# Two variance steps behind the second norm, the third a tick later, and the core's own image pairs at every eighth place

## What was changed

The first two variance steps, which stood in gap 1 (ahead of the second norm) and gap 2 of a round's first tick, both stand in gap 2 (behind the second norm). The third step, with the own pairs' extra subtraction, stood in gap 3 of that tick, ahead of `add_conv`; it stands in gap 1 of the next tick, behind `normalize` and ahead of `second_norm`. The own pairs are 4, 12, 20, ... 60 instead of 0 to 7; the images are mapped so that each core still keeps its 16.

```diff
+SPREAD = PAIRS // OWN_PAIRS
+OWN_AT = 4
...
+def is_own(pair):
+
+    return 0 <= pair < PAIRS and pair % SPREAD == OWN_AT
+
+
+def owns_before(pair):
+
+    return len(range(OWN_AT, max(pair, 0), SPREAD))
+
+
+def images_of(pair):
+
+    if is_own(pair):
+        return 0, 2 * owns_before(pair)
+    other = pair - owns_before(pair)
+    return 1 + other // OWN_PAIRS, 2 * (other % OWN_PAIRS)
...
-        self.own = self.pair < OWN_PAIRS
+        self.own = is_own(self.pair)
...
-                if p < OWN_PAIRS:
+                if is_own(p):
                     events.append((TPI * (p + 1) + LAG_CONV, store_x1, (p,)))
                     events.append((TPI * p + LAG_U, store_rstd, (p,)))
...
-                    if 0 <= n - 3 < OWN_PAIRS:
+                    if is_own(n - 3):
                         act.activation(msq[32:64, n % 3], sums[32:64, 0:TN], ACT.Square)
                         act.wait_ge(s_norm, (n - 1) * NSTEPS)
                         act.activation(newton[32:64, :], sums[64:96, 0:TN], ACT.Square)
-                    if OWN_PAIRS <= n - 1 < PAIRS:
+                    if n <= PAIRS and not is_own(n - 1):
                         act.activation(msq[32:64, (n + 2) % 3], sums[32:64, 0:TN], ACT.Square)
...
-                if at == (0, 1):
+                if at == (0, 2):
 
 
                     dve.wait_ge(s_msq, n)
                     at_least(dve, s_norm, (n - 2) * NSTEPS + 2)
                     dve.tensor_tensor(var[0:64, :], sums[64:128, 0:TN], msq[0:64, n % 3], ALU.subtract).then_inc(s_sub, 1)
-                elif at == (0, 2):
                     dve.wait_ge(s_sub, 2 * n - 1)
                     dve.tensor_tensor(var[32:64, :], sums[0:32, 0:TN], var[32:64, :], ALU.add).then_inc(s_sub, 1)
-                elif at == (0, 3):
+                elif at == (1, 1):
                     dve.wait_ge(s_sub, 2 * n)
-                    if 0 <= n - 3 < OWN_PAIRS:
+                    if is_own(n - 3):
                         dve.tensor_tensor(var[32:64, :], var[32:64, :], newton[32:64, :], ALU.subtract).then_inc(s_own_sub, 1)
-                        dve.wait_ge(s_own_sub, n - 2)
+                        dve.wait_ge(s_own_sub, owns_before(n - 2))
                     dve.tensor_scalar(var[0:64, :], var[0:64, :], 0.0, epsc[:, 0:1], ALU.max, ALU.add).then_inc(s_var, 1)
```

More of the change, by code:

```diff
@@ L106, in pairs_loaded, with roots_stored @@
     return len(range(pair % slots, pair + 1, slots)) - len(range(pair % slots, PIECED, slots))
+def is_own(pair):
[7 more added lines that the diff above has]
+    return 1 + other // OWN_PAIRS, 2 * (other % OWN_PAIRS)
+def roots_stored(kept, pairs):
+    return 32 * len([p for p in range(min(pairs, PAIRS)) if is_own(p) and (p + 3) % 2 == kept])
 class Step:
@@ L135, in pair_tokens @@
     def pair_tokens(blocks, pair):
-        first = 2 * (pair % OWN_PAIRS)
-        return blocks[pair // OWN_PAIRS][first:first + 2].rearrange("b c h w -> b c (h w)")
+        core, first = images_of(pair)
+        return blocks[core][first:first + 2].rearrange("b c h w -> b c (h w)")
     with ExitStack() as ctx:
@@ L395, in store_x1 @@
                 sp.wait_ge(s_x1, (p + 1) * TPI)
-                sp.dma_start(x1_dram[2 * p:2 * p + 2].rearrange("b c t -> c b t"),
+                first = 2 * owns_before(p)
+                sp.dma_start(x1_dram[first:first + 2].rearrange("b c t -> c b t"),
                              xs[:, p % XSLOTS]).then_inc(s_x1st, 16)
@@ L401, in store_rstd @@
                 sp.wait_ge(s_norm, (p + 3) * NSTEPS)
+                image = 2 * owns_before(p)
                 for q in range(2):
                     first = 64 * q + 32 + OWN_ROW
-                    sp.dma_start(rstd_dram[q, 2 * p:2 * p + 2].rearrange("b (g t) -> (b g) t", g=TPI),
+                    sp.dma_start(rstd_dram[q, image:image + 2].rearrange("b (g t) -> (b g) t", g=TPI),
                                  rstd[(p + 3) % 2][first:first + 2 * TPI, :]).then_inc(s_rst[(p + 3) % 2], 16)
@@ L458, in _ @@
             for i in range(2):
-                sp.wait_ge(s_rst[i], 32 * OWN_PAIRS // 2)
+                at_least(sp, s_rst[i], roots_stored(i, PAIRS))
             sp.wait_ge(s_xn, STEPS)
@@ L619, in tick @@
                     if n >= 5:
-                        act.wait_ge(s_rst[n % 2], 32 * min((n - 3) // 2, OWN_PAIRS // 2))
+                        at_least(act, s_rst[n % 2], roots_stored(n % 2, n - 4))
                     act.copy(rstd[n % 2][0:64, :], newton).then_inc(s_norm, 1)
@@ L780, in second_norm @@
                 if t.own and t.g == 0:
-                    dve.wait_ge(s_x1st, 16 * (t.pair + 1))
+                    dve.wait_ge(s_x1st, 16 * (owns_before(t.pair) + 1))
                 turn, at = t.n // (AGG * TPI), t.n % (AGG * TPI)
```

## The computation

```python
# x: (128, 128, 56, 56) float32
x = x + conv(_ln_c(x), conv_W)           # norm over channels, 3-tap convolution
t = to_tokens(x)
Wx = einsum('bti,hi->bth', _ln_t(t), W)  # second norm over channels, projection
mean, var = Wx.mean((0, 1)), Wx.var((0, 1))   # over all 128 images
Wx = (Wx - mean) * rsqrt(var + 1e-5) * gamma + beta
y_t = sigmoid(Wx_t + y_{t-1} @ V.T)      # recurrence over the 3136 tokens
out = from_tokens(t + y)

def _ln_c(v, eps=1e-6):
    m = jnp.mean(v, axis=1, keepdims=True)
    s = jnp.var(v, axis=1, keepdims=True)
    return (v - m) / jnp.sqrt(s + eps)
```

## Baseline

| What | us |
|---|---|
| median of 3 runs | 2645.15 |
| profiled execution, time | 2647.0 |
| profiled execution, span | 2645.2 |
| PE busy | 2459.3 (93%) |
| DVE busy | 2194.8 (83%) |
| ACT busy | 2074.7 (78%) |
| POOL busy | 2130.5 (81%) |

### Its profile

One profiled execution on the slowest core, in us unless ns is written; L12 is line 12 of the kernel. 1 busy time (PEld: TensorE's weight loads), 2 busy tenths in 40 slices (PEclk: granted clock), 3 DMA queues, 4 the chain that ended last, 5 costly groups with the idle time before them and its releaser, 6 DMA issues. The chain is left out here.

```text
span 2645.2 us, 50188 instructions; the slowest of 8 cores (2638.0 to 2645.2 us)
## 1 busy us (share of the span) xinstructions
PE 2459.3 (93%) x17838; PEld 1017.3 (38%) x17838; DVE 2194.8 (83%) x3535; ACT 2074.7 (78%) x3800; POOL 2130.5 (81%) x1217
## 2 busy tenths in 40 slices
PE   5899999999999999999999999999999999799996
PEld 1233333333333333333333333333333333266664
DVE  4677778888888888888888888888888888789995
ACT  3677778888888888888888888888888887677774
POOL 5687779999999899989989999899999996634444
PEclk7999999999999999999999999999999999999998
DMA  8978787777766677777777777777777772445522
GB/s 209 279 233 253 231 226 195 196 196 194 191 189 183 178 189 188 190 181 187 187 191 195 196 196 195 187 186 187 192 190 188 191 188 98 147 147 196 196 98 99
DMA packets 82093, 498.57 MB, mean 188 GB/s; under 512 B 9848, under 2 KB 18092, under 8 KB 67756
## 3 DMA queue, kind: packets, MB, share of 16 engines
q1 hardware_dynamic: 81844, 495.31, 68.9%
HBM read 437.27 MB, written 51.69 MB: 185 GB/s over the span
## 5 line engine op out<-in xcount | busy, mean ns | idle before, releaser
L364 POOL TENSOR_TENSOR arena<-arena 128x896 f32<-128x896 f32 x440 | 919.9, 2091 | 251.2 <-ACT arena L615 250.2
L545 POOL TENSOR_TENSOR arena<-arena 128x896 f16<-128x896 f32 x448 | 858.4, 1917 | 24.4 <-ACT arena L627 19.3
L980 PE MATMUL banks<-arena,cw_all 64*128 64x448 f16 x7056 | 753.9, 355 | 58.1 <-DVE arena L776 58.1
L776 DVE TENSOR_TENSOR arena<-arena,banks 128x896 f32<-128x896 f32 x448 | 484.7, 1082 | 183.8 <-PE banks L980 181.8
L591 ACT CAST arena<-banks 128x448 f16<-128x448 f32 x448 | 235.2, 525 | 391.5 <-DVE banks L763 389.9
L995 PE MATMUL banks<-arena,wc_h 128*128 128x448 f16 x1792 | 487.4, 354 | 34.4 <-ACT banks L635 32.1
L980 PEld LDWEIGHTS banks<-arena,cw_all 64*128 64x128 f16 x7056 | 320.7, 94 | 464.9 <-issue 210.2
L787 DVE SCALAR_TENSOR_TENSOR arena<-arena,banks 128x896 f32<-128x896 f32 x448 | 483.2, 1079 | 9.5 <-PE banks L968 7.2
L1012 PE MATMUL banks<-arena,sel_pair 128*32 128x448 f32 x896 | 431.4, 565 | 39.7 <-DVE arena L364 17.5
L615 ACT ACTIVATE arena<-arena 128x896 f32<-128x896 f32 x448 | 420.8, 940 | 26.9 <-DMA arena<-r 19.3
L1014 PE MATMUL banks<-arena,sel_pair 128*32 128x448 f32 x896 | 432.9, 566 | 0.0
(11 more groups left out here) (140 smaller groups left out, 2932.5 us busy)
## 6 DMA issues: line engine op xcount, KB each, us to landing
arena<-x SPq DMA_DIRECT2D x64, 1792.0 KB, 10.2
arena<-r SPq DMA_DIRECT2D x124, 784.0 KB, 17.4
arena<-x SPq DMA_DIRECT2D x64, 1344.0 KB, 15.3
arena<-r SPq DMA_DIRECT2D x132, 448.0 KB, 11.9
arena<-r SPq DMA_DIRECT2D x124, 336.0 KB, 15.6
x_dram<-arena SPq DMA_DIRECT2D x8, 3136.0 KB, 20.0
arena<-x_dram SPq DMA_DIRECT2D x4, 6272.0 KB, 22.9
out_x<-arena SPq DMA_DIRECT2D x4, 6272.0 KB, 18.8
```

The costliest lines, as they stand in the source:

```text
L364: eng.tensor_tensor(low, low, two_steps(k + TN, up_at(t)), ALU.add).then_inc(s_fold, 1)
L545: pool.tensor_tensor(ul[:, t.n % USLOTS], xs[:, t.pair % XSLOTS, :, TN * t.g:TN * (t.g + 1)], uh[:, t.n % USLOTS], ALU.subtract).then_inc( ...
L776: dve.tensor_tensor(v, v, cbank[:, :, 0:TN], ALU.add).then_inc(s_x1, 1)
L980: return pe.matmul(cbank[:, i, 0:TN], w[half, tap, :], rows, start=first, stop=last)
```

## Expected

The prediction took TensorE to bound the first pass, standing still once a norm round because VectorE is late. Its terms, 45 + 12 - 4, gave about 50 us and a time of 2595 us, between 2550 and 2640 us.

## Timing with the edit

New time over old: 0.9643, so faster.

The changed kernel takes 2557.38 us (median of 4 runs, 2552.4 to 2557.69); the ratio of the mean times to the kernel before is 0.9643, 95% interval 0.9588 to 0.9698, so it is faster by 3.6%. By this measure the kernel before takes 2642.4 us (12 executions, 2639.4 to 2645.7; on another chip 2642.0) and the changed kernel 2549.6 us: 93 us less.

A forecast was written before the change was run, and what follows sets the result against it.

The forecast's parts named there:

- the wait in each round: The convolution on TensorE waits 0.96 us for add_conv behind the third variance step; about 64 us over the 64 rounds.
- The moved step: Third variance step behind the next normalize: starts about 1295.4 us inside GpSimd's subtraction, takes about 1.9 us; low part 0.7 us late.
- the first wait: The convolution's 0.96 us wait for add_conv; nearly all of it stays, moved to the low part needed in the next tick.
- A gain in the tick after: ScalarE and VectorE run some 0.8 us earlier there; put at 0.7 us a round, 45 us in all.
- The long round: Round whose third step took 2.80 us, running into GpSimd's subtraction too; some four at 3 us can't come back, giving 12 us.
- The own pairs' sums: The own pairs' extra sums are moved, not removed; the additional square in their rounds costs some 4 us.

## Review

### Why the prediction was right, and where it fell short

The main cause: in the kernel before, the third variance step (a `tensor_scalar` with input and output in SBUF) stood ahead of `add_conv`, and while GpSimd's fold ran the step did not end before it (it ended 0.25 us behind it). The convolution on TensorE waited for `add_conv`, 0.96 us in a usual round, and one tick later the projection waited 0.57 us for ScalarE, which the same delay had made late. By the Trainium skill ("SBUF — State Buffer", section "Who interferes with whom") VectorE and GpSimd share one pair of SBUF ports, and the one that comes second waits; the trace agrees in that the step ended 0.25 us behind the fold. With the step alone moved behind the next normalize, the kernel fell from 2642 to 2570 us; with it left in place but one operand taken from PSUM, so that it no longer waited for GpSimd (0.59 us in the median instead of 1.51), to 2592 us. The first two steps alone moved gave no difference (ratio 1.0005, interval 0.9979 to 1.0031), and another 27 us once the third was out of the way: 2543 us, with the own pairs at their old places. The whole change measured 2550 us.

The 1.4 us that a round away from own pairs got shorter (33.95 to 32.55 us) can be read from the starts of TensorE's ticks. The first tick of a round fell from 5.59 us to 4.54 us where the moved step slips in and to 5.29 us where it doesn't: 0.67 us in the mean. The tick behind it fell from 5.26 us to 4.61 or 4.76 us: 0.57 us. The tick ahead of it fell from 4.68 to 4.54 us, which also happens with the first two steps alone moved, but there the first tick is 5.74 us and takes it back.

Point by point:

- *TensorE bounds the first pass, and the wait in each round comes from the third step ahead of `add_conv`.* Right. The convolution's idle time fell from 58.1 to 1.0 us over the span. The step "ends 0.2 us behind the fold" is 0.25 us.
- *The moved step will start just behind the start of GpSimd's subtraction, take about 1.9 us, and leave nearly all of the first wait, moved.* This is the step that failed. It holds in about one round of two, and there the wait is 0.68 us instead of 0.96. In the other the step comes 0.12 us ahead of the subtraction, takes 0.44 us, and TensorE waits for nothing. The forecast put the step 0.3 us behind the start of the subtraction. That is where it comes (0.31 us) with the third step alone moved; what was left out is that the first two steps' move brings VectorE some 0.4 us earlier. So the changed kernel has it 0.12 us ahead in a round of that kind, and 0.38 us behind only where bn_aggr (0.53 us) stands before it. With bn_aggr moved a tick later the step took 0.44 us in 31 of 53 rounds instead of 18, and the kernel was 14 us shorter still. Where the forecast kept nearly all of this wait, the first tick got 0.67 us shorter in the mean, and the tick ahead of it 0.14 us with the first two steps, to which the forecast gave no term.
- *A gain in the tick after, because ScalarE and VectorE run earlier, put with the rest of the first wait at 0.7 us a round, 45 us.* Right, and this tick alone gave 0.57 us. The forecast read it from VectorE's wait for ScalarE's cast (1.02 us), which is not on the engine that bounds the pass; what shortens the tick is TensorE's own wait there, for ScalarE's square: 27.9 us in 49 waits before and 1.4 us in 2 after, from 400 to 2180 us. It stayed (30.3 us in 53) when the step was made short in its old place, and was gone (0.3 us) when the step alone was moved. That is the larger part of why moving the step (2570 us) is worth 22 us more than making it short (2592 us).
- *The long round can't come back, 12 us.* The reasoning held in the main: GpSimd's next fold now waits for ScalarE, so the longest step is 2.27 us instead of 3.38, and TensorE's wait behind it was 0.68 us and not 2.80. The size was off: the forecast took four such rounds at 3 us. The profiled core had three, each of which lengthened its pair of rounds by about 2 us (69.8 to 70.0 us instead of 67.9); core 1 of the same execution had none (its longest wait of this kind was 1.0 us), and ended 3.3 us earlier. And three rounds of the changed kernel's profiled core still have a step of 2.25 to 2.27 us, each some 0.9 us longer than its like.
- *The own pairs' sums are moved and not removed, some 4 us lost.* About right in size: with the steps moved the kernel was 6 us shorter without the spread (2543 us against 2550, measured apart). With the steps at their old places the spread made no difference that can be told from none (ratio 0.9984, 0.9937 to 1.0031). That the additional square is what costs it wasn't shown. Where these go was read only in part: near an own pair the moved step takes 1.96 us in the changed kernel, and 0.45 us in most of the own pairs' rounds where these lie together at the start (the steps moved, the own pairs not spread). Which wait behind that costs the 6 us wasn't isolated.

The sum forecast was about 50 us; 93 were measured. By an estimate over 64 rounds, the first tick's 0.67 us a round, 43 us, which the forecast put at nearly nothing, is the size of the whole difference; the others are smaller and go both ways. The time, 2557 us against 2595, lies inside the stated range, near its lower end; the prediction gave a change within 2% a larger chance (0.54) than the gain of over 2% that came (0.42).

### What to carry to other kernels

Where an instruction of one engine is held up by another engine's, as VectorE's was by GpSimd's here, it should stand where the other engine is between instructions or must wait for its outcome, and not ahead of the work that a third engine waits for; look for it by the spread of durations of one and the same instruction (0.44 to 3.38 us here), not by idle time. An earlier start ahead of such a wait was worth nothing, as the first two steps alone show; take the wait away first, then the small things count. Price a change by the waits of the engine that bounds the pass, all of them: here a second one, of 0.57 us and a tick later, hung on the same instruction. And before saying on which side of the other engine's start a moved instruction falls, look at every kind of round: here 0.53 us of work in each second one decided it.

### What the runs showed of the hardware

- A VectorE `tensor_scalar` of 64x448 float32 in SBUF takes 0.44 us; held up by GpSimd it ends 0.25 us behind the end of GpSimd's recorded instruction in three kernels (1295.43 behind 1295.17, 655.75 behind 655.50, 1294.25 behind 1294.00). In most rounds it gets in between two GpSimd instructions that follow each other without a gap, and the second of these is then 0.15 us longer, 2.05 to 2.08 us against the 1.9 us that it takes elsewhere. In three rounds of the kernel before (2.80 to 3.38 us) and three of the changed one (2.25 to 2.27 us) it missed that place and ended behind the second.
- The same operation as a `scalar_tensor_tensor` with a broadcast PSUM column takes 0.55 to 0.61 us in all 64 executions, whatever GpSimd is doing.
- In the long round of the kernel before, TensorE stood idle for 2.80 us; in the stretch behind it the granted clock was 0.54, about the lower of its two levels (1.2 and 2.4 GHz), and its convolution took 3.41 us instead of 1.91. Behind waits of 0.55, 0.96 and 1.10 us it took 1.91 us. The windows of that trace (us, busy of PE, PEld, DVE, ACT, POOL, clock, DMA share, GB/s):

```profile
1122.80:1126.70 3.90, 1.10 (x6) 0.41 (x5) 3.90 (x4) 0.00 (x0) 2.52 (x2) 0.97 1.03 232
1126.70:1130.10 3.40, 3.39 (x22) 1.42 (x26) 2.47 (x5) 2.97 (x5) 0.21 (x1) 0.54 1.01 218
```
